# A post-norm decoder layer with eight experts: plain writes of expert rows to two places per token

## The chip, the core and the metric

The kernel runs on one core of one Trainium2 chip. The metric is device time in microseconds (us), the median over executions. TensorE (PE in the profile) multiplies matrices, VectorE (DVE) and ScalarE (ACT) do elementwise work, GpSimd (POOL) does small elementwise work and issues the indirect DMAs, and SyncE (SP) issues the plain DMAs. All DMAs run on 16 DMA engines.

## The reference

The layer has 4096 tokens (4 sequences of 1024) of width 256. Self-attention with a position bias, cross-attention and a feed-forward part follow each other, each added to its input and normalised. The change touches the feed-forward part only, so only that is shown:

```python
scores = jax.nn.softmax(xf @ Wg.T, axis=-1)                 # 8 experts
expert_weights, expert_indices = jax.lax.top_k(scores, K)   # K = 2
expert_weights = expert_weights / expert_weights.sum(-1, keepdims=True)
gates = (one_hot(expert_indices, E) * expert_weights[..., None]).sum(axis=1)
h1 = _lora_in(xf, W1, b1, A1, B1)       # 256 -> 512, low-rank part added
h3 = _lora_in(xf, W3, b3, A3, B3)
g = jax.nn.silu(h1) * h3
y_e = _lora_out(g, W2, b2, A2, B2)      # 512 -> 256
y = jnp.einsum('te,ted->td', gates, y_e)
x = _layernorm(x + y)
```

The kernel computes only the two chosen experts of each token. Each token so has two weighted expert rows, and its output row is the normalised sum of its residual row and these two.

## The kernel before, in words

The front and the self-attention fill the span up to about 600 us, the cross-attention with the routing that to about 818 us, and the experts the rest.

**Routing.** The tokens go through cross-attention in 8 chunks of 512 (`NCH`, `CH`; `TT` = 4 tiles of 128 rows per chunk). The finished rows of a chunk stand in SBUF in `x2_all`, 259 numbers per row: the 256 of the token, its number, its weight and the code of its first expert. SP also stores them to `y_sum` in DRAM (`keep_x2`, L1054). POOL writes each row twice into the DRAM list `sorted`, once for each chosen expert (L1176). VectorE makes the tables that cut the sorted rows into 71 tiles (`NT`) of at most 128 rows of one expert, in an order in which the rows of early chunks come first. Unused rows of a tile are padded with dummy rows.

**Experts.** Each of the 71 tiles goes through the engines in this way:

- POOL gathers its 128 rows from `sorted` (L2505, four buffers). SP copies its expert's two 256x512 matrices within SBUF, from the array of all experts to a ring of three (L2490, two DMAs of 512 KB per tile).
- TensorE turns the rows (L2551, two transposes), ScalarE copies them out (L2591), TensorE multiplies by both matrices (`hidden`, L2562, 32 matmuls), VectorE adds the biases (L2634), ScalarE applies SiLU (L2595), VectorE multiplies (L2643), TensorE multiplies by the third matrix (`out`, L2572, 8 matmuls), VectorE adds the bias (L2652).
- ScalarE multiplies by the token's weight (`weigh_out`, L2601) into one of two buffers `y`. It waits until the scatter two tiles before has landed (`y_stored`).
- POOL scatters the 128 rows to `y_sum` with an add at the destination (`scatter`, L2516). Two tiles may add to the same row, so each scatter waits until the one before has landed.

TensorE's order is written out: `hidden(s+1)`, the transposes of tile s+2, `out(s)`. On ScalarE the copy of the transposed rows of tile s+2 and SiLU of tile s+1 stand ahead of `weigh_out(s)`, and the copy for tile s+3 stands behind it. On POOL `gather(s+5)` stands ahead of `scatter(s)`.

**Output.** When the last tile that can hold rows of a chunk has landed, SP loads the chunk's 512 summed rows from `y_sum` back to `x2_all` (`load_rows`, L2468), VectorE takes the statistics (L2664) and moments (`spreads`, L2673 to L2680), POOL the roots (`roots`, L2527 to L2531), ScalarE normalises (L2606), and SP stores them (`store_rows`, L2475). For chunks 0 to 6 this is strewn among the tiles by the rule `at(s, behind)`; the last chunk's comes behind the last tile, with half of its rows normalised by VectorE (L2698).

## Time and profile before

| | us |
|---|---|
| median of 3 runs | 1255.95 |
| lowest, highest | 1247.1, 1269.84 |
| the profiled execution | 1263.46 |
| its span (first to last instruction) | 1261.7 |

The span is 1.8 us shorter than the profiled execution's own time. Busy time of the engines over the span: TensorE 1182.9 us (94%), VectorE 852.5 (68%), ScalarE 786.9 (62%), GpSimd 772.5 (61%). The profile puts an instruction's wait down to the event that released it; where an engine's order is fixed, a wait of one instruction holds up everything behind it on that engine. Matmul rows overlap each other, so a row of 32 matmuls of 3.73 us and the row behind it may share some time: the distance between two starts is the pace, not the sum of durations.

### The profile page before, as it was taken

The numbers are of one execution on the slowest core, as the hardware profiler recorded it, in microseconds if no ns is written. First come the engines' busy times: TensorE is split into PE (matmuls) and PEld (weight loads), VectorE is DVE, ScalarE is ACT, GpSimd is POOL, SyncE is SP. The second block draws the span as 40 slices with busy tenths as digits, with TensorE's granted clock in tenths as the row PEclk, the third lists the DMA queues.
The fourth block names the chain that finished last, engine by engine and source line by source line (L and its number), as shares of the span: only waits on it lengthen the run. The fifth ranks groups of instructions, "written<-read, shape, count | busy, mean of one in ns | idle before, by whom it ended". The sixth has DMA issues, their size and how long they took to land.

```text
span 1261.7 us, 28344 instructions
## 1 busy us (share of the span) xinstructions
PE 1182.9 (94%) x10786; PEld 681.7 (54%) x10786; DVE 852.5 (68%) x1548; ACT 786.9 (62%) x952; POOL 772.5 (61%) x512
## 2 busy tenths in 40 slices
PE   7999999999999999999999898879999999999991
PEld 3554333333333333332444443469999999988981
DVE  4456899899989998998558787624445554544542
ACT  4556999999999999999566666222223332222221
POOL 2235788888878888888266987634445544544442
PEclk9999999999999999999999999989999999999996
DMA  7797855495559544462477955667788887787862
GB/s 229 222 339 254 248 86 87 88 274 85 89 81 271 86 78 77 82 129 75 118 190 179 229 168 176 211 226 240 243 256 242 266 273 231 239 263 218 253 204 67
DMA packets 134080, 232.53 MB, mean 184 GB/s; under 512 B 31465, under 2 KB 80398, under 8 KB 133622
## 3 DMA queue, kind: packets, MB, share of 16 engines
q1 hardware_dynamic: 108456, 184.09, 50.2%
q0 software_dynamic: 20864, 35.61, 14.4%
q10 hardware_dynamic: 4622, 10.96, 2.8%
q8 instruction: 90, 1.47, 0.5%
q14 instruction: 48, 0.39, 0.1%
HBM read 103.88 MB, written 52.79 MB: 124 GB/s over the span
## 4 chain that ended last, share of the span: by engine, by line
PE 52%; DMA 16%; DVE 15%; issue 6%; ACT 5%; POOL 5%; ACTq 0%; SPq 0%; DVEq 0%; POOLq 0%
DMA y_sum<-stage,xp_place_of 15%; PE xp_ps_h L2562 10%; PE sa_o L729 9%; PE sa_sum L715 9%; DVE sa_probs L769 8%; PE xp_ps_y L2572 4%; PE qp_ps L319 4%; PE sa_factor L715 4%; PE qp_ps L346 2%; ACT sa_probs L795 2%; POOL sorted L1176 1%; ACT stage L2601 1%; DVE sa_o_out L747 1%; PE cb_misc L1361 1%; PE cb_l L1377 1%
## 5 line engine op out<-in xcount | busy, mean ns | idle before, releaser
L769 DVE TENSOR_TENSOR sa_probs<-sa_sum,sa_strips 128x1024 f32<-128x1024 f32 x352 | 413.2, 1219 | 42.3 <-PE sa_sum L715 41.6
L819 POOL TENSOR_TENSOR sa_probs<-sa_probs,sa_factors 128x1024 f32<-128x1024 f32 x160 | 383.2, 2395 | 93.4 <-ACT sa_probs L789 93.4
L795 ACT ACTIVATE sa_probs<-sa_probs 128x1024 f32<-128x1024 f32 (+1 forms) x256 | 342.6, 1382 | 0.0
L2562 PE MATMUL xp_ps_h<-arena,big 128*128 128x128 f32 x2272 | 268.5, 277 | 9.6 <-ACT arena L2591 8.9
L2562 PEld LDWEIGHTS xp_ps_h<-arena,big 128*128 128x128 f32 x2272 | 264.7, 193 | 19.4 <-ACT arena L2591 15.9
L729 PE MATMUL sa_o<-sa_probs,sa_v 128*17 128x512 f32 x2048 | 265.7, 594 | 0.8 <-POOL sa_probs L819 0.6
L2516 POOL DMA_INDIRECT y_sum<-stage,xp_place_of x71 | 114.2, 1609 | 189.4 <-ACT stage L2601 98.5
L715 PE MATMUL sa_sum<-sa_qk 97*32 97x512 bf16 x2816 | 201.0, 381 | 10.8 <-DVE sa_probs L769 4.0
L715 PEld LDWEIGHTS sa_sum<-sa_qk 97*32 97x32 bf16 x2816 | 63.2, 95 | 228.7 <-DVE sa_probs L769 130.1
L2601 ACT ACTIVATE stage<-arena,xp_weight_of 128x256 f32<-128x256 f32 x71 | 36.1, 508 | 210.2 <-DMA y_sum<-stage,xp_place_of 144.4
L789 ACT ACTIVATE sa_probs<-sa_factor 128x1024 f32<-128x1024 f32 x160 | 163.9, 1024 | 3.4 <-PE sa_factor L715 2.3
L2572 PE MATMUL xp_ps_y<-big,arena 128*128 x568 | 134.5, 380 | 1.3 <-DVE arena L2643 1.3
L2572 PEld LDWEIGHTS xp_ps_y<-big,arena 128*128 128x128 f32 x568 | 102.5, 190 | 12.6 <-issue 1.7
L715 PE MATMUL sa_factor<-sa_qk 97*32 97x512 bf16 x1280 | 97.9, 382 | 1.0 <-ACT sa_probs L789 0.7
L2505 POOL DMA_INDIRECT arena<-sorted,ro_row_of x71 | 73.0, 1028 | 39.4 <-issue 21.1
L2631 DVE CAST xp_place_of<-arena 128x1 uint32<-128x1 f32 x71 | 10.9, 154 | 117.3 <-PE xp_ps_h L2562 117.3
L729 PEld LDWEIGHTS sa_o<-sa_probs,sa_v 128*17 128x17 f32 x2048 | 55.8, 99 | 58.4 <-ACT sa_probs L795 3.8
L586 POOL TENSOR_TENSOR qp_parts<-qp_rest,qp_parts 128x512 bf16<-128x512 f32 x32 | 38.1, 1197 | 79.9 <-ACT qp_parts L390 79.9
L2643 DVE TENSOR_TENSOR arena<-arena 128x512 f32<-128x512 f32 x71 | 49.3, 694 | 54.7 <-ACT arena L2595 54.7
L2634 DVE TENSOR_TENSOR arena<-xp_ps_h,arena 128x1024 f32<-128x1024 f32 x71 | 86.2, 1215 | 0.0
L1555 ACT ACTIVATE big<-cb_l,arena 77x1024 f32<-77x1024 f32 x64 | 68.4, 1106 | 26.6 <-PE cb_l L1377 23.3
L1176 POOL DMA_INDIRECT sorted<-x_all,ro_place_u x64 | 65.3, 1020 | 22.4 <-issue 19.8
(258 smaller groups left out, 1242.0 us busy)
## 6 DMA issues: line engine op xcount, KB each, us to landing
big<-big SPq DMA_DIRECT2D x142, 512.0 KB, 3.7
sa_qk<-qstack SPq DMA_DIRECT2D x90, 128.0 KB
sa_qk<-kstack SPq DMA_DIRECT2D x90, 128.0 KB
sa_strips<-line SPq DMA_DIRECT2D x3, 3840.0 KB, 17.9
oT<-sa_o_out SPq DMA_DIRECT2D x32, 256.0 KB, 2.4
kstack<-qp_parts SPq DMA_DIRECT2D x48, 128.0 KB, 3.3
qstack<-qp_parts SPq DMA_DIRECT2D x48, 128.0 KB
sa_factors<-factor_line SPq DMA_DIRECT2D x3, 1920.0 KB, 22.0
```

What stands on the lines that cost most here:

```text
L715: last = nc.tensor.matmul(into[c * KEYS:(c + 1) * KEYS, a, :], k[m % 2][:, h, at:at + KEYS], q[m % 2][:, h, ih * CH:(ih + 1) * CH], start= ...
L729: last = nc.tensor.matmul(ps_o[n % 2][32 * h:32 * h + VW, :], v[m % 2][:, jt, VW * h:VW * (h + 1)], probs[s % RING][:, h, :], start=(jt == ...
L769: nc.vector.tensor_tensor(probs[s % RING][:, 2 * half:2 * half + 2, :], ps_sum[sums_before(s, half) % 2][:, :, :], strips[hg % 2][:, 2 * h ...
L789: nc.scalar.activation(probs[s % RING][:, 2:4, :], ps_factor[:, :, :], ACT.Exp, scale=0.25).then_inc(factor_exp, 1)
L795: nc.scalar.activation(probs[s % RING][:, 0:heads, :], probs[s % RING][:, 0:heads, :], ACT.Exp, scale=0.25).then_inc(exp_done, 1)
L819: nc.gpsimd.tensor_tensor(probs[s % RING][:, 2:4, :], probs[s % RING][:, 2:4, :], factors[hg % 2][:, :, c1 - CH:c1][:, :, ::-1], ALU.mult) ...
L1176: nc.gpsimd.indirect_dma_start(out=io["sorted"], out_offset=bass.IndirectOffsetOnAxis(ro["place_u"][:, tile, n:n + 1], 0), in_=x2_all[:, t ...
L2505: pool.indirect_dma_start(out=x[s % XRING][:, 0:ROW].bitcast(I32), out_offset=None, in_=io["sorted"], in_offset=bass.IndirectOffsetOnAxis( ...
L2516: pool.indirect_dma_start(out=io["y_sum"], out_offset=bass.IndirectOffsetOnAxis(place_of[:, s:s + 1], 0), in_=y[s % 2][:, :], in_offset=No ...
L2562: last = nc.tensor.matmul(ps_h[parity % 2][:, n, m * P:(m + 1) * P], w_now[s % WRING][:, n, k, m * P:(m + 1) * P], xT[parity % 2][:, k, :] ...
L2572: last = nc.tensor.matmul(ps_y[parity % 2][:, 0:D], g[parity % 2][:, k, :], w2[:, e, k, :], start=(k == 0), stop=(k == KH - 1))
L2634: nc.vector.tensor_tensor(h[i][:, :, :].rearrange("p n (m c) -> p (n m) c", c=P), ps_h[i][:, :, :].rearrange("p n (m c) -> p (n m) c", c=P ...
```

## The change

The two expert rows of a token no longer meet in DRAM. The list `y_two` has two rows per token, one for each chosen expert, and dummy rows; each scatter writes plainly, waits for no other scatter, and has three buffers instead of two (`DUMMIES`, `YRING` = 3). The place is computed from the token's number (now kept with 2048 added) and from whether this expert is the token's first choice. The residual rows stay in `x2_all`: the eight stores of L1054 and the zeroing of the dummy sums go. When a chunk's tiles have landed, SP loads both lists' 512 rows into a buffer `parts` (two DMAs of 512 KB; four of 256 KB for the last chunk), and VectorE adds the one and then the other onto `x2_all`. For chunks 0 to 6 the adds stand behind the bias of the tiles where statistics and moments stood before; the statistics come two tiles later, the moments directly behind them, and moments, roots and normalisation one tile later than before. Rows within a chunk are laid out as (tile, partition) instead of (partition, tile). Ahead of the first tile, the matrices of the second tile wait for the first tile's gathered rows; before, those of the third did.

```diff
+DUMMIES = 3
...
-def store_x2(eng, io, x2_all, c, done):
-
-    eng.dma_start(io["y_sum"][c * CH:(c + 1) * CH, :].rearrange("(t p) d -> p t d", p=P),
-                  x2_all[:, c * TT:(c + 1) * TT, 0:D]).then_inc(done, 16)
-
...
             load_routing_constants(sp, io, ro, consts_loaded)
-            sp.dma_start(io["sorted"][2 * E_ * T:2 * E_ * T + 2 * P, :], io["dummies"]).then_inc(dummies_stored, 16)
-            sp.dma_start(io["y_sum"][T:T + 2 * P, :], io["zeros"]).then_inc(dummies_stored, 16)
-
-            def keep_x2(c):
-                sp.wait_ge(normed2, TT * (c + 1))
-                store_x2(sp, io, x2_all, c, ro["x2_stored"])
+            sp.dma_start(io["sorted"][2 * E_ * T:2 * E_ * T + DUMMIES * P, :], io["dummies"]).then_inc(dummies_stored, 16)
...
 
-            keep_x2(4)
             load_w2(0)
-            keep_x2(5)
             load_w2(1)
             load_w2(2)
-            keep_x2(6)
             load_w2(3)
-            keep_x2(NCH - 1)
-            sp.wait_ge(dummies_stored, 32)
+            sp.wait_ge(dummies_stored, 16)
...
         WRING = 3
+        YRING = DUMMIES
         now = CrossSpace(big[:, 3 * WSIZE:])
         w_now = [now.take(P, 2, KT, HID) for i in range(WRING)]
+        parts = now.take(P, 2, TT, D)
...
-        y = [stage[:, i * D:(i + 1) * D] for i in range(2)]
+        y = [stage[:, i * D:(i + 1) * D] for i in range(2)] + [space.take(P, D) for i in range(2, YRING)]
...
-        y_stored = [sem(f"y_stored{i}") for i in range(2)]
+        y_stored = [sem(f"y_stored{i}") for i in range(YRING)]
...
             def load_rows(c):
-                tile = last_tile(c)
-                sp.wait_ge(y_stored[tile % 2], 16 * (tile // 2 + 1))
-                sp.dma_start(chunk_rows(c), io["y_sum"][chunk_of(c), :].rearrange("(p t) d -> p t d", t=TT)
-                             ).then_inc(rows_loaded[c % 2], 16)
+                tiles = last_tile(c) + 1
+                for i in range(YRING):
+                    sp.wait_ge(y_stored[i], 16 * ((tiles + YRING - 1 - i) // YRING))
+                if c >= 1:
+                    sp.wait_ge(stat_done, (TT + 5) * (c - 1) + 2)
+                for half in range(1 if c < NCH - 1 else 2):
+                    own = slice(0, TT) if c < NCH - 1 else slice(half * TT // 2, (half + 1) * TT // 2)
+                    for n in range(2):
+                        rows = io["y_two"][n * T + c * CH + own.start * P:n * T + c * CH + own.stop * P, :]
+                        sp.dma_start(parts[:, n, own, :], rows.rearrange("(t p) d -> p t d", p=P)
+                                     ).then_inc(biases_loaded if half else rows_loaded[n], 16)
 
             def store_rows(c):
                 sp.wait_ge(normed, TT * (c + 1) - (TT // 2 if c == NCH - 1 else 0))
                 if c == NCH - 1:
-                    sp.wait_ge(stat_done, NCH * (TT + 3) + TT // 2)
-                sp.dma_start(io["out"][chunk_of(c), :].rearrange("(p t) d -> p t d", t=TT), chunk_rows(c)
+                    sp.wait_ge(stat_done, NCH * (TT + 5) + 2 + TT // 2)
+                sp.dma_start(io["out"][chunk_of(c), :].rearrange("(t p) d -> p t d", p=P), chunk_rows(c)
                              ).then_inc(rows_stored, 16)
 
             for s in range(NT):
...
                 e = sp.value_load(tile_expert[0:1, s:s + 1], min_val=0, max_val=E_ - 1)
-                if s == WRING - 1:
+                if s == 1:
                     sp.wait_ge(x_loaded[0], 16)
                 if s >= WRING:
                     sp.wait_ge(h_ready, s - WRING + 1)
                 for n in range(2):
                     sp.dma_start(w_now[s % WRING][:, n, :, :], w13[n][:, e, :, :]).then_inc(w_loaded[s % WRING], 16)
 
-            for i in range(2):
-                sp.wait_ge(y_stored[i], 16 * ((NT + 1 - i) // 2))
             load_rows(NCH - 1)
             store_rows(NCH - 2)
             store_rows(NCH - 1)
...
                 pool.wait_ge(y_done, s + 1)
-                if s == 0:
-                    pool.wait_ge(ro["x2_stored"], 16 * NCH)
-                else:
-                    pool.wait_ge(y_stored[(s - 1) % 2], 16 * ((s - 1) // 2 + 1))
-                pool.indirect_dma_start(out=io["y_sum"], out_offset=bass.IndirectOffsetOnAxis(place_of[:, s:s + 1], 0),
-                                        in_=y[s % 2][:, :], in_offset=None, compute_op=ALU.add).then_inc(y_stored[s % 2], 16)
+                pool.indirect_dma_start(out=io["y_two"], out_offset=bass.IndirectOffsetOnAxis(place_of[:, s:s + 1], 0),
+                                        in_=y[s % YRING][:, :], in_offset=None).then_inc(y_stored[s % YRING], 16)
 
             pool.wait_ge(ro["tables_made"], 2)
...
                     scatter(s - 5)
-                    c = at(s - 5, last_tile(0) + 6)
+                    c = at(s - 5, last_tile(0) + 7)
                     if c is not None:
                         roots(c)
...
                 act.wait_ge(y_summed, s + 1)
-                if s >= 2:
-                    act.wait_ge(y_stored[s % 2], 16 * (s // 2))
-                nc.scalar.activation(y[s % 2][:, :], y_sum[s % 2][:, :], ACT.Copy, scale=weight_of[:, s:s + 1]).then_inc(y_done, 1)
+                if s >= YRING:
+                    act.wait_ge(y_stored[s % YRING], 16 * (s // YRING))
+                nc.scalar.activation(y[s % YRING][:, :], y_sum[s % 2][:, :], ACT.Copy, scale=weight_of[:, s:s + 1]).then_inc(y_done, 1)
 
             def normalise(c, tiles):
...
                 for half in range(2):
-                    c = at(s, last_tile(0) + 8 + half)
+                    c = at(s, last_tile(0) + 9 + half)
                     if c is not None:
                         normalise(c, (2 * half, 2 * half + 1))
-            normalise(NCH - 2, (2, 3))
+            normalise(NCH - 2, range(TT))
             normalise(NCH - 1, (0, 1))
 
...
                 dve.wait_ge(h_ready, s + 1)
-                nc.vector.tensor_copy(place_of[:, s:s + 1], x[s % XRING][:, D:D + 1]).then_inc(numbered, 1)
                 nc.vector.tensor_scalar(chosen_first[s % 2], x[s % XRING][:, D + 2:ROW], ro["code"][:, s:s + 1], 0.5,
                                         ALU.is_equal, ALU.subtract).then_inc(numbered, 1)
                 nc.vector.tensor_tensor(h[i][:, :, :].rearrange("p n (m c) -> p (n m) c", c=P),
                                         ps_h[i][:, :, :].rearrange("p n (m c) -> p (n m) c", c=P),
                                         b13[:, e, :].unsqueeze(2).to_broadcast([P, 2 * KH, P]), ALU.add).then_inc(biased, 1)
-                dve.wait_ge(numbered, 3 * s + 2)
+                dve.wait_ge(numbered, 3 * s + 1)
+                nc.vector.scalar_tensor_tensor(out=place_of[:, s:s + 1], in0=chosen_first[s % 2], scalar=-float(T),
+                                               in1=x[s % XRING][:, D:D + 1], op0=ALU.mult, op1=ALU.add).then_inc(numbered, 1)
                 nc.vector.tensor_scalar(weight_of[:, s:s + 1], chosen_first[s % 2], x[s % XRING][:, D + 1:D + 2], 0.5,
                                         ALU.mult, ALU.add).then_inc(numbered, 1)
...
 
-            def statistics(c):
-                dve.wait_ge(rows_loaded[c % 2], 16 * (c // 2 + 1))
-                for t in range(TT):
+            def add_part(c, n, after, own=slice(0, TT)):
+                if n == 1:
+                    dve.wait_ge(stat_done, after)
+                summed = nc.vector.tensor_tensor(chunk_rows(c)[:, own, :], chunk_rows(c)[:, own, :], parts[:, n, own, :], ALU.add)
+                done[0] += 1
+                summed.then_inc(stat_done, 1)
+                return done[0]
+
+            def statistics(c, after, tiles=range(TT)):
+                dve.wait_ge(stat_done, after)
+                for t in tiles:
                     last = counted(nc.vector.bn_stats(stats[c % 2][:, t, :], chunk_rows(c)[:, t, :]))
                 return last
...
                 if c is not None:
-                    stat_at = statistics(c)
+                    dve.wait_ge(rows_loaded[0], 16 * (c + 1))
+                    summed_at = add_part(c, 0, None)
                 c = at(s, last_tile(0) + 6)
                 if c is not None:
-                    spreads(c, stat_at)
-            spreads(NCH - 1, statistics(NCH - 1))
+                    dve.wait_ge(rows_loaded[1], 16 * (c + 1))
+                    summed_at = add_part(c, 1, summed_at)
+                c = at(s, last_tile(0) + 7)
+                if c is not None:
+                    spreads(c, statistics(c, summed_at))
+            for half in range(2):
+                own = slice(half * TT // 2, (half + 1) * TT // 2)
+                if half == 0:
+                    dve.wait_ge(rows_loaded[0], 16 * NCH)
+                    dve.wait_ge(rows_loaded[1], 16 * NCH)
+                else:
+                    dve.wait_ge(biases_loaded, 64)
+                summed_at = add_part(NCH - 1, 1, add_part(NCH - 1, 0, None, own), own)
+                stat_at = statistics(NCH - 1, summed_at, range(own.start, own.stop))
+            spreads(NCH - 1, stat_at)
             dve.wait_ge(offset_done, NCH)
             for t in range(TT // 2, TT):
```

SP's order at the start of the experts, before (`big<-big` is the copy of one matrix into the ring; ISA and TENSOR_LOAD rows read the tile's expert):

```order
L2484 TENSOR_LOAD ro_tile_expert [waits w13_added,tables_made]
L2484 ISA x2
L2490 ISA
L2490 DMA big<-big 128x1024
L2490 ISA
L2490 DMA big<-big 128x1024
L2484 TENSOR_LOAD ro_tile_expert
L2484 ISA x2
L2490 ISA
L2490 DMA big<-big 128x1024
L2490 ISA
L2490 DMA big<-big 128x1024
```

and with the change:

```order
L2474 TENSOR_LOAD ro_tile_expert [waits w13_added,tables_made]
L2474 ISA x2
L2480 ISA
L2480 DMA big<-big 128x1024
L2480 ISA
L2480 DMA big<-big 128x1024
L2474 TENSOR_LOAD ro_tile_expert
L2474 ISA x2
L2480 ISA [waits xp_x_loaded0]
L2480 DMA big<-big 128x1024
L2480 ISA
L2480 DMA big<-big 128x1024
```

The wait for the first gathered rows (`xp_x_loaded0`) now stands ahead of the third copy instead of the fifth.

VectorE's order at the end of the program, behind the bias of the last tile, before (`stage` holds the statistics):

```order
L2652 TENSOR_TENSOR arena<-xp_ps_y,arena 128x256
L2664 BN_STATS stage<-x_all 128x6 [waits xp_rows_loaded1]
L2664 BN_STATS stage<-x_all 128x6 x3
L2673 TENSOR_TENSOR stage<-stage 128x4 [waits xp_stat_done,xp_offset_done]
L2674 TENSOR_TENSOR stage<-stage 128x4x2
```

and with the change, from the bias of the last tile but one:

```order
L2637 TENSOR_TENSOR arena<-xp_ps_y,arena 128x256
L2657 BN_STATS stage<-x_all 128x6 [waits xp_stat_done]
L2657 BN_STATS stage<-x_all 128x6 x3
L2666 TENSOR_TENSOR stage<-stage 128x4 [waits xp_stat_done,xp_offset_done]
...
L2637 TENSOR_TENSOR arena<-xp_ps_y,arena 128x256
L2649 TENSOR_TENSOR x_all<-x_all,big 128x2x256 [waits xp_rows_loaded1,xp_rows_loaded0]
L2649 TENSOR_TENSOR x_all<-x_all,big 128x2x256 [waits xp_stat_done]
L2657 BN_STATS stage<-x_all 128x6 [waits xp_stat_done]
L2657 BN_STATS stage<-x_all 128x6
L2649 TENSOR_TENSOR x_all<-x_all,big 128x2x256 [waits xp_biases_loaded]
L2649 TENSOR_TENSOR x_all<-x_all,big 128x2x256 [waits xp_stat_done]
```

Chunk 6's statistics and moments now stand ahead of the last tile's bias, and the last chunk has two halves with two adds (L2649) and two statistics each (the second half's statistics follow).

GpSimd's order at the end, before:

```order
L2516 DMA y_sum<-stage,xp_place_of 4352x256 [waits xp_y_stored1,xp_y_done,xp_numbered]
L2527 TENSOR_TENSOR stage<-stage,ro_eps 128x4 [waits xp_normed,xp_var_done]
L2529 TENSOR_TENSOR stage<-stage,ro_exponent 128x4 [waits xp_rstd_done]
L2531 TENSOR_TENSOR stage<-stage 128x4 [waits xp_rstd_done]
L2516 DMA y_sum<-stage,xp_place_of 4352x256 [waits xp_y_stored0,xp_y_done,xp_numbered]
L2516 DMA y_sum<-stage,xp_place_of 4352x256 [waits xp_y_stored1,xp_y_done,xp_numbered]
```

and with the change:

```order
L2500 DMA y_two<-stage,xp_place_of 8576x256 [waits xp_y_done,xp_numbered]
L2511 TENSOR_TENSOR stage<-stage,ro_eps 128x4 [waits xp_normed,xp_var_done]
L2513 TENSOR_TENSOR stage<-stage,ro_exponent 128x4 [waits xp_rstd_done]
L2515 TENSOR_TENSOR stage<-stage 128x4 [waits xp_rstd_done]
L2500 DMA y_two<-stage,xp_place_of 8576x256 [waits xp_y_done,xp_numbered]
```

No scatter waits for another any more, and the roots of chunk 6 stand ahead of the last scatter, where before they stood ahead of the last but one.

## Rows read from the trace of the kernel before

**Rows 1.** Waits, 820 us to the end: waiting instruction <- releaser: total us, times, longest.

```profile
ACT stage L2601 <- DMA y_sum<-stage,xp_place_of: 144.4, 36, 6.6
POOL y_sum L2516 <- ACT stage L2601: 98.5, 34, 5.7
PEld xp_ps_h L2562 <- ACT arena L2591: 15.9, 18, 2.5
```

**Rows 2.** One line's instructions, L2516 (the scatters): ns min/median/max, then landing.

```profile
L2516 POOL DMA_INDIRECT y_sum<-stage,xp_place_of x71: 1548/1582/2084, 843.7 to 1244.9; - x71
...
DMA to landing us min/median/max: 3.7/4.8/8.1
```

**Rows 3.** Timeline of TensorE, tiles 2, 33 and 70: start us, us, instruction, count.

```profile
840.24 0.94 PE L2562 MATMUL xp_ps_h<-arena,big 128*128 128x128 f32 x7
...
1011.31 3.73 PE L2562 MATMUL xp_ps_h<-arena,big 128*128 128x128 f32 x32
...
1228.28 3.73 PE L2562 MATMUL xp_ps_h<-arena,big 128*128 128x128 f32 x32
```

**Rows 4.** Windows: stretch, length, busy us of five engines, PE clock, DMA share, GB/s.

```profile
820.00:822.00 2.00, 0.00 (x0) 0.00 (x0) 0.00 (x0) 0.00 (x0) 0.00 (x0) 0.85 1.03 380
...
950.00:1000.00 50.00, 50.00 (x381) 48.13 (x380) 26.58 (x70) 15.69 (x32) 25.23 (x21) 1.00 0.84 260
```

**Rows 5.** Timeline, start of the experts: start us, us, instruction, [idle before <- releaser].

```profile
816.50 12.20 SPq L2490 DMA_DIRECT2D big<-big  x6
...
817.90 0.96 POOL L1176 DMA_INDIRECT sorted<-x_all,ro_place_u  x1 [0.30 <-issue]
...
824.58 1.01 POOL L2505 DMA_INDIRECT arena<-sorted,ro_row_of  x1 [5.72 <-DMA sorted<-x_all,ro_place_u]
...
827.53 0.66 PE L2551 MATMUL xp_ps_x<-arena 128*128 128x128 f32 x2 [9.21 <-DMA arena<-sorted,ro_row_of]
...
834.65 3.81 PE L2562 MATMUL xp_ps_h<-arena,big 128*128 128x128 f32 x32 [0.52 <-issue]
```

**Rows 6.** One line's instructions, L2490 (matrix copies), 815 to 835 us: landing.

```profile
DMA to landing us min/median/max: 3.3/4.1/5.6
```

**Rows 7.** One line's instructions, L2505 (the gathers), whole span: landing.

```profile
DMA to landing us min/median/max: 2.7/3.6/7.5
```

**Rows 8.** The page's part 5: group x count, busy us, mean ns, idle before it.

```profile
L2643 DVE TENSOR_TENSOR arena<-arena 128x512 f32<-128x512 f32 x71 | 49.3, 694 | 54.7 <-ACT arena L2595 54.7
```

**Rows 9.** Instructions on the tile x_all: duration ns min/median/max, first and last start.

```profile
L1713 DVE TENSOR_TENSOR big<-big,x_all x8: 1225/1226/1273, 644.0 to 790.9; 128x1024 f32<-128x1024 f32 x8
```

**Rows 10.** Timeline, end of the program: start us, us, instruction.

```profile
1236.79 0.78 POOL L2527 TENSOR_TENSOR stage<-stage,ro_eps 128x4 f32<-128x4 f32 x1
1237.16 0.42 DVE L2652 TENSOR_TENSOR arena<-xp_ps_y,arena 128x256 f32<-128x256 f32 x1 [1.74 <-PE xp_ps_y L2572]
...
1238.78 0.19 POOL L2531 TENSOR_TENSOR stage<-stage 128x4 f32<-128x4 f32 x1
1239.57 0.51 ACT L2601 ACTIVATE stage<-arena,xp_weight_of 128x256 f32<-128x256 f32 x1 [3.61 <-DMA y_sum<-stage,xp_place_of]
...
1244.88 1.55 POOL L2516 DMA_INDIRECT y_sum<-stage,xp_place_of  x1 [3.02 <-DMA y_sum<-stage,xp_place_of]
1248.67 0.57 SPq L2468 DMA_DIRECT2D x_all<-y_sum  x1
...
1253.06 1.41 DVE L2664 BATCH_NORM_STATS2 stage<-x_all 128x6 f32<-128x256 f32 x4 [15.47 <-DMA x_all<-y_sum]
1254.57 0.17 DVE L2673 TENSOR_TENSOR stage<-stage 128x4 f32<-128x4 f32 x1
```

**Rows 11.** DMA queues, 1244.3 to 1248.66 us (one scatter alone): packets, MB, share of 16 engines.

```profile
q0 software_dynamic: 144, 0.13, 25.1%
```

**Rows 12.** DMA queues, 1257.9 to 1261.7 us (one 512 KB row store alone).

```profile
q1 hardware_dynamic: 528, 0.52, 38.9%
```

**Rows 13.** Timeline, 944 to 949 us: VectorE's product and a scatter side by side.

```profile
945.44 0.69 DVE L2643 TENSOR_TENSOR arena<-arena 128x512 f32<-128x512 f32 x1 [0.57 <-ACT arena L2595]
945.51 2.08 POOL L2516 DMA_INDIRECT y_sum<-stage,xp_place_of  x1 [3.14 <-DVE xp_weight_of L2638]
```

More of the change, by code:

```diff
@@ L1805, in _ @@
             nc.vector.memset(ro["before"][:, 0, :], 0.0)
-            step(nc.vector.tensor_copy(x2_all[:, :, D], ro["tokens"][:, :]))
+            step(nc.vector.tensor_scalar(x2_all[:, :, D], ro["tokens"][:, :], float(T // 2), None, ALU.add))
             dve.wait_ge(cc["rec_done"], B)
@@ L2047, in _ @@
                 sp.wait_ge(chunk_done, 1 + NCH)
[L2048 removed]
+                sp.dma_start(big[:, :], io["saved"]).then_inc(saved, 16)
                 sp.wait_ge(saved, 32)
[L2050 to L2051 removed]
                 sp.sem_inc(ended, 1)
@@ L2714, in decoder_layer @@
     scratch("rec", [H, T])
-    scratch("sorted", [2 * E_ * T + 2 * P, ROW], I32)
+    scratch("sorted", [2 * E_ * T + DUMMIES * P, ROW], I32)
     scratch("saved", [P, 4 * WSIZE])
-    scratch("y_sum", [T + 2 * P, D])
+    scratch("y_two", [2 * T + DUMMIES * P, D])
     io["out"] = io["out"].rearrange("b s d -> (b s) d")
@@ L2731, in decoder_layer @@
             ro = routing_space(nc, late)
-            ro |= {n: late.enter_context(nc.semaphore(n)) for n in ("chosen", "placed", "weighed", "weights_exp", "x2_stored",
+            ro |= {n: late.enter_context(nc.semaphore(n)) for n in ("chosen", "placed", "weighed", "weights_exp",
                                                                     "late_copied", "tables_made", "flag_set", "w13_added", "w2_loaded")}
```

13 lines of the change are left out of this document (3 added, 10 removed).

## The prediction

> **What bounds the kernel now.** I read the waits first, then the one line that most of them end at, then TensorE's pace, and last the start and the end of the expert stage row by row.
>
> The waits of the expert stage [rows 1] show ScalarE idle for 144.4 us in 36 waits until a scatter to `y_sum` had landed, and TensorE's weight loads held up 15.9 us by ScalarE's copies of the turned rows (L2591). These belong together: `weigh_out(s)` (L2601) stands ahead of the copy for tile s+3 on ScalarE, so while it waits for a landing, TensorE's next rows are late. The scatters are a chain of their own. Each takes 4.8 us to land in the median and 8.1 at most [rows 2], and the next one is issued only then. How much a step adds to the landing shows the last scatter [rows 10]: GpSimd was busy some 1.55 us with the one before and then idle 3.02 us until its landing, 4.6 us from start to start, where the shortest landing is 3.7 [rows 2]: 0.9 us more. So the chain's step is about 4.8 + 0.9 = 5.7 us.
>
> TensorE's own step is 5.52 us: `hidden` of tile 2 starts at 840.24 and that of tile 33 at 1011.31, 171.07 us for 31 tiles [rows 3], with TensorE busy 50.00 of 50 us at full clock [rows 4]. From there to tile 70 (1228.28) it takes 216.97 us for 37 tiles, 5.86 us each: the chain, which had fallen behind slowly, now sets the pace. That is what the change acts on. In the cross-attention before, none of the longer waits ends at the stores of the residual rows, and nothing waits for them before the first scatter.
>
> **The change, part by part.** Against the profiled execution's 1263.46 us (span 1261.7), which is 7.5 us above the median of the runs.
>
> *Stores of the residual rows gone.* Nine stores less on SP's queue (eight of rows, one of zeros). SP reaches the following waits early anyway, and the DMAs lay beside work that did not wait for them: 0. If that cover were wrong, it is a gain, not a loss.
>
> *Second tile's matrices behind the first rows.* At 816.50 SP issues the copies for two tiles, 4 x 512 KB, while GpSimd issues its last write to `sorted` at 817.90; that lands only when the first gather starts, at about 823.8 to 824.58 [rows 5], and from 820 to 822 the DMA engines are full at 380 GB/s [rows 4]. Without the second tile's 1.05 MB the queues are empty 1.05/0.380 = 2.8 us earlier, so the last write, the gather and the first `hidden` are too. Lower bound 0 (the write is late by its own backlog), upper 3.2 us: a gather's fastest landing is 2.7 us [rows 7], which would put it at 820.6. I take 2.8, since the queues are full in just this stretch. The price: those matrices start when the first rows have landed (827.5 before, 824.7 then), with 0.5 us between the two issues, and land within 5.6 us at worst [rows 6], at 830.8. TensorE wants them at 834.65 - 2.8 = 831.9. Hidden, with 1 us to spare in the worst case; without that cover, each us late is a us lost, once. TensorE's clock had halved while it was idle (0.85 in 820 to 822, [rows 4]); I leave that as it is.
>
> *The scatters.* No scatter waits for another; `weigh_out(s)` waits for scatter s-3. A landing of 4.8 us (8.1 at most) against three steps of 16.6 us is covered. Then TensorE's pace holds to the end: 68 steps from tile 2 to 70 of 5.518 us are 375.2 instead of 1228.28 - 840.24 = 388.0: -12.8. This is the full gain and its upper bound; the lower bound is 0 (next part).
>
> *What now stands in the way of that pace.* VectorE gets two adds per chunk, 128x1024 with both inputs in SBUF: 1226 ns [rows 9], in tiles where it had 1.41 us of statistics and about 0.7 us of moments (five operations like that at 1254.57, [rows 10]) before; and in a third tile statistics and moments together, 2.1 us. VectorE is busy 26.58 of 50 us [rows 4], some 2.9 of each 5.52. With 2.1 us it stays below 5.52. The place of the row is computed by one more input (128x1) in place of a cast, behind the bias instead of ahead of it: nothing on the way to SiLU. SP's `store_rows(c-1)` now waits for a normalisation one tile later and holds up the row loads and the matrices queued behind it by some 4 us (an estimate from the order: one tile less the slack it had); the matrices are issued three tiles ahead (over 13 us) and land in 4.1 [rows 6]; the row loads are wanted two tiles later. The DMA engines: a 512 KB row transfer costs 38.9% of 16 x 3.8 us = 23.7 us of engine time [rows 12], one more per chunk; an adding scatter of 128 KB costs 25.1% of 16 x 4.36 = 17.5 [rows 11], three times as much per byte. If a plain one costs what rows cost, 5.9, eight of them save 93; if it saves nothing, the share goes from 0.84 [rows 4] up by 23.7/(16 x 44) = 0.03. Either way below 1. I take 0.
>
> *The end.* From the start of `hidden(70)` (H = 1228.28) to its last scatter (1244.88) it took 16.6 us, to the row load (1248.67) 20.4, to the moments (1254.57) 26.3 [rows 10]. With the change: the bias of tile 70, H + 8.9, has chunk 6's statistics and moments ahead of it (2.1 us in 1.74 us of idle time): done at H + 9.7, weighed (0.51) at H + 10.3. Chunk 6's roots stand ahead of the last scatter on GpSimd and begin when the moments are done, H + 9.3; they take 1236.79 to 1238.97, 2.2 us, and 0.5 to the next issue: the scatter starts at H + 12.0. Its landing: 3.7 with the add [rows 2], 2.7 the fastest gather [rows 7]; I take 3.1, as the generation of descriptors shrinks from 1.55 [rows 10] to about 1.0 [rows 5]. Row loads at H + 15.2; the second of the first pair is issued 0.57 later and lands in the 4.4 us that the one load took (1248.67 to 1253.06): H + 20.2. Each half then costs two adds of 694 ns [rows 8] (128x512) and two statistics of 0.35, with gaps about 2.4 us; the second pair lands meanwhile: moments at H + 25.0. That is -1.3 us against 26.3; -3.5 if the smaller loads and the scatter land faster, +1 if not.
> The Trainium skill ("DMA: Bandwidth & Descriptors", section "Anatomy of one DMA — SWDGE (gpsimd) path") gives a DMA issued from GpSimd a fixed 2.0 us and 436 GB/s; by it the last scatter would land in 2.3 us plus about 1.0 us of descriptors, an estimate of 3.3 us from that page, and the sum would be 0.2 us longer. No row here shows a plain indirect write landing alone.
>
> The sum: -2.8 - 12.8 - 1.3 = -16.9, 1246.6 us for an execution like the profiled one. The median of the runs is 7.5 us lower. The part of the kernel that can differ from run to run by DMA landings is just the chain that goes, so I do not carry all of that over: halfway is 1246.6 - 3.75, about **1243 us**.
>
> **The rivals.**
>
> *The pace stays* at 5.7 us because another wait takes the chain's place (a late gather, VectorE's adds). Against it: the first 31 tiles ran at 5.52 with all of these present but the adds. Then only start and end remain: 1263.46 - 4.1 = 1259.4, for the median some 1255. Chance 0.10.
>
> *Slower: the adds hold up GpSimd.* VectorE's product with two SBUF inputs ran from 945.44 and the scatter from 945.51, and that scatter took 2.08 us where the median is 1.58 [rows 13, 2]: half a us lost beside an operation of 0.69. An add of 1.23 us could cost about 1.1, and it falls behind the bias, where the scatter is due. If all 16 adds, and the products of each second tile with 0.5, were paid on the path, that is 16 x 1.1 + 35 x 0.5 = 35 us against 16.9: 1282, for the median some 1277. It decides only once GpSimd has no slack. It is busy 25.23 of 50 us [rows 4], 2.8 of 5.52 per tile, and a plain scatter takes less. Chance 0.04.
> The Trainium skill ("SBUF — State Buffer", section "Who interferes with whom") says that VectorE with two SBUF inputs and a GpSimd instruction that reads SBUF exclude each other for the whole instruction. By that rule the adds are worse than their own 1226 ns; the rows 13 agree that there is a loss, of 0.5 us.
>
> *The second tile's matrices are late* by more than they save: at most 2 or 3 us, once. It moves the forecast within its range; chance 0.2 within the main case.
>
> *The scatter's wait was not the cause*, and ScalarE's 144 us are idle time without cost. Against it: TensorE's step changes from 5.52 to 5.86 just where these waits begin. Then -4 us as in the first rival; counted there.
>
> **How the numbers follow.** The forecast case (0.86) gives 1239 (all of the 7.5 us carried over) to 1247 (none), and the bounds of start and end add -2.6 and +5. Medians of few runs move by half the spread shown, 22.7 us, in the worst case. So the range is 1230 to 1257; it takes in the first rival. What a measurement of this kernel can tell from no change is about 2%, 25 us. Faster by more than that needs under 1231: 0.12. Slower, over 1281: 0.03. Within: 0.85.
>
> **What would show it.** Right: `hidden` starts 5.52 us apart up to tile 70, ScalarE's L2601 waits for no landing, first `hidden` at about 826, last scatter 12 us after H, moments 25 after H. Wrong: steps above 5.6 us in tiles with adds (VectorE); the second `hidden` waiting for matrices; a DMA share near 1; scatters well over 1.6 us on GpSimd beside adds.

## The result, and the profile after

The changed kernel takes 1249.16 us in the median (1246.42 to 1252.63, 20 runs), the kernel before 1257.88 (1247.1 to 1269.84, 20 runs): 8.7 us less by the medians. The ratio is 0.9952, with a 95% interval of 0.9929 to 0.9975; it leaves out executions more than 1.5% above a kernel's fastest, which are five of before and none of after, so it shows less than the medians do. Forecast was 1243 against a median of 1255.95, 13 us less; the new median lies 6.8 us below that one and 8.7 below the one measured beside it, inside the range, but half to two thirds of what was forecast. What changed most is the spread: 22.7 us before, 6.2 us after, with the fastest executions within 0.7 us of each other.

The profiled execution of after took 1250.33 us (span 1248.5), that of before 1263.46 (1261.7). The chain that ended last (the page's part 4, shares of the span by engine; in before PE 52%, DMA 16%) and the waits from 820 us on (as in [rows 1]) of after:

```profile
PE 68%; DVE 15%; issue 5%; POOL 4%; ACT 4%; DMA 3%; SPq 0%; DVEq 0%; ACTq 0%; POOLq 0%
```

```profile
POOL arena L2493 <- DVE xp_weight_of L2623: 109.4, 64, 6.8
...
ACT stage L2585 <- DVE arena L2637: 86.3, 48, 2.6
POOL y_two L2500 <- ACT stage L2585: 71.6, 42, 4.5
```

No engine of the tile loop waits for a scatter's landing any more: `weigh_out` (L2585) waits for VectorE's sum, as it should. The scatter's own line, with a row for each of the two arrays its three buffers lie in, and its landing (as in [rows 2]), and TensorE's tiles 2, 33 and 70 (as in [rows 3]):

```profile
L2500 POOL DMA_INDIRECT y_two<-stage,xp_place_of x48: 969/983/1027, 846.2 to 1229.5; - x48
L2500 POOL DMA_INDIRECT y_two<-arena,xp_place_of x23: 969/984/1000, 857.0 to 1220.9; - x23
...
DMA to landing us min/median/max: 2.4/3.2/5.7
```

```profile
842.79 3.73 PE L2546 MATMUL xp_ps_h<-arena,big 128*128 128x128 f32 x32
...
1013.86 3.73 PE L2546 MATMUL xp_ps_h<-arena,big 128*128 128x128 f32 x32
...
1218.03 3.73 PE L2546 MATMUL xp_ps_h<-arena,big 128*128 128x128 f32 x32
```

375.24 us for 68 tiles, 5.518 each, against 388.04 before. The windows (as in [rows 4]) show TensorE without a gap, and the DMA engines empty from about 824 us until the first gather:

```profile
820.00:822.00 2.00, 0.60 (x6) 0.19 (x2) 0.00 (x0) 1.02 (x1) 0.96 (x1) 1.00 0.85 320
824.00:826.00 2.00, 0.00 (x0) 0.00 (x0) 0.00 (x0) 0.00 (x0) 0.00 (x0) 0.50 0.08 25
826.00:828.00 2.00, 0.00 (x0) 0.00 (x0) 0.00 (x0) 0.00 (x0) 0.75 (x1) 0.50 0.00 0
950.00:1000.00 50.00, 50.00 (x384) 48.14 (x383) 29.48 (x67) 15.73 (x32) 21.94 (x21) 1.00 0.74 270
```

The start of the experts (as in [rows 5]) and the end (as in [rows 10]):

```profile
820.19 0.96 POOL L1171 DMA_INDIRECT sorted<-x_all,ro_place_u  x1 [0.30 <-issue]
827.25 0.99 POOL L2493 DMA_INDIRECT arena<-sorted,ro_row_of  x1 [6.10 <-DMA sorted<-x_all,ro_place_u]
...
831.32 2.07 PE L2546 MATMUL xp_ps_h<-arena,big 128*128 128x128 f32 x8 [0.47 <-ACT arena L2575]
```

```profile
1228.24 0.51 ACT L2585 ACTIVATE stage<-arena,xp_weight_of 128x256 f32<-128x256 f32 x1 [2.57 <-DVE arena L2637]
...
1229.55 1.03 POOL L2500 DMA_INDIRECT y_two<-stage,xp_place_of  x1 [0.50 <-issue]
1232.07 1.92 SPq L2458 DMA_DIRECT2D big<-y_two  x4
1234.04 11.55 SPq L2465 DMA_DIRECT2D out<-x_all  x2
1235.69 1.42 DVE L2649 TENSOR_TENSOR x_all<-x_all,big 128x512 f32<-128x512 f32 x2 [7.48 <-DMA big<-y_two]
...
1239.43 1.42 DVE L2649 TENSOR_TENSOR x_all<-x_all,big 128x512 f32<-128x512 f32 x2 [1.54 <-DMA big<-y_two]
...
1241.74 0.17 DVE L2666 TENSOR_TENSOR stage<-stage 128x4 f32<-128x4 f32 x1
```

Between the two profiled executions the difference adds up: the last write to `sorted` starts 2.29 us later (817.90 to 820.19), it takes 0.4 us more to the first gather and 0.1 less from there to tile 2, the 68 tiles take 12.80 us less, and the end from `hidden(70)` (H) on 2.95 less (33.42 to 30.47): -13.2. So the pace did in this pair exactly what was forecast. The question is why the medians moved by less.

### The profile page after: what moved, and what is told of

It reads as the page before. It is cut to its first block, busy times and chain, and to the rows that moved or that the text cites. A ratio compares the mean times of both kernels' runs of the same rounds, so it can differ in the third digit from the quotient of the medians.

```text
span 1248.5 us, 28384 instructions
## 1 busy us (share of the span) xinstructions
PE 1177.8 (94%) x10786; PEld 682.3 (55%) x10786; DVE 873.5 (70%) x1566; ACT 793.0 (64%) x952; POOL 744.1 (60%) x512
## 4 chain that ended last, share of the span: by engine, by line
PE 68%; DVE 15%; issue 5%; POOL 4%; ACT 4%; DMA 3%; SPq 0%; DVEq 0%; ACTq 0%; POOLq 0%
PE xp_ps_h L2546 20%; PE xp_ps_y L2556 10%; PE sa_sum L716 9%; PE sa_o L730 9%; DVE sa_probs L770 8%; PE sa_factor L716 4%; PE qp_ps L320 4%; ACT sa_probs L796 2%; POOL sorted L1171 1%; PE qp_ps L347 1%; PE xp_ps_x L2535 1%; DVE sa_o_out L748 1%; PE cb_misc L1345 1%; PE cb_l L1361 1%; PE cb_misc L1325 1%
## 5 line engine op out<-in xcount | busy, mean ns | idle before, releaser
L716 PE MATMUL sa_sum<-sa_qk 97*32 97x512 bf16 x2816 | 200.3, 380 | 11.7 <-DVE sa_probs L770 4.8
L2493 POOL DMA_INDIRECT arena<-sorted,ro_row_of x71 | 88.9, 1253 | 123.0 <-DVE xp_weight_of L2623 109.4
L2500 POOL DMA_INDIRECT y_two<-stage,xp_place_of x48 | 47.4, 987 | 78.9 <-ACT stage L2585 71.6
L2615 DVE TENSOR_SCALAR stage<-arena,ro_code 128x1 f32<-128x1 f32 x71 | 15.2, 214 | 110.5 <-PE xp_ps_h L2546 107.7
L2575 ACT ACTIVATE arena<-xp_ps_x 128x256 f32<-128x256 f32 x71 | 27.3, 384 | 96.5 <-PE xp_ps_x L2535 96.2
L2579 ACT ACTIVATE arena<-arena 128x512 f32<-128x512 f32 x71 | 44.8, 631 | 62.3 <-DVE arena L2617 62.3
L2585 ACT ACTIVATE stage<-arena,xp_weight_of 128x256 f32<-128x256 f32 x48 | 24.4, 508 | 86.3 <-DVE arena L2637 86.3
```

The costliest lines, as they stand in the source:

```text
L716: last = nc.tensor.matmul(into[c * KEYS:(c + 1) * KEYS, a, :], k[m % 2][:, h, at:at + KEYS], q[m % 2][:, h, ih * CH:(ih + 1) * CH], start= ...
L2493: pool.indirect_dma_start(out=x[s % XRING][:, 0:ROW].bitcast(I32), out_offset=None, in_=io["sorted"], in_offset=bass.IndirectOffsetOnAxis( ...
```

## The experiments

**Before, profiled again** (three more executions, kernel unchanged).

> The kernel before, unchanged, for a second profile. Theory (a chain on the edge): TensorE's step is 5.52 us until the adding scatters fall behind, then 5.7 to 5.9; where this happens differs from execution to execution, so the time lies anywhere from 1247 to 1270 us, and it is 1247 to 1250 plus the sum of what the steps exceed 5.52, within 2 us. Rival (the profile shown was typical): the scatters fall behind at tile 33 to 36 again. For the cross-attention: the last write of rows to the sorted list starts at 817.9 within 1 us if the 2.3 us by which it came later in the changed kernel are the change's, or differs by 1 to 3 us if they are chance.

> The kernel before, unchanged, profiled a third time. Theory (near-critical chain): the adding scatters that wait for each other need about as long for a step (landing 4.3 to 4.8 us and 0.9 us to the next issue) as TensorE needs for a tile (5.52 us), so an execution either keeps up (TensorE steps of 5.52 us to the last tile, last scatter about 12 us after the last hidden product, 1247 to 1251 us) or falls behind at some tile and pays 0.2 to 0.5 us for each tile after it (1252 to 1273 us). The time of this execution should be 1249 us plus what its steps lost against 5.52 us, and ScalarE should wait for landings only where steps were lost. Rival (the time differs elsewhere, in the parts ahead of the first gather, or in the end): steps of 5.52 us whatever the time, and the difference in another stretch.

> The kernel before, unchanged, profiled a fourth time, for the same question as the run ahead of it: theory, 1249 us plus the sum of what the steps lost against 5.52 us, anywhere from 1247 to 1273 us; rival, the steps are 5.52 us and another stretch differs.

They took 1249.04, 1252.36 and 1275.55 us. This table splits the span of every profile (us, from the timelines; "to gather" is from the start of the last write to `sorted` to the first gather):

| kernel | last write | to gather | hidden(2) | 2 to 70 | H to end | span |
|---|---|---|---|---|---|---|
| before, first profile | 817.90 | 6.68 | 840.24 | 388.04 | 33.42 | 1261.7 |
| before, second | 819.56 | 6.80 | 841.78 | 375.25 | 30.17 | 1247.2 |
| before, third | 821.74 | 6.78 | 843.96 | 375.25 | 31.39 | 1250.6 |
| before, fourth | 827.62 | 6.54 | 849.99 | 390.96 | 32.85 | 1273.8 |
| after | 820.19 | 7.06 | 842.79 | 375.24 | 30.47 | 1248.5 |
| after, again | 823.72 | 7.00 | 846.37 | 375.25 | 29.78 | 1251.4 |

In the second profile the old kernel keeps up with TensorE to the last tile, at the speed of the new one, and there is nothing for the change to gain in the tiles. Its tiles 2 and 70, and all that ScalarE's `weigh_out` waited for:

```profile
841.78 3.73 PE L2562 MATMUL xp_ps_h<-arena,big 128*128 128x128 f32 x32
...
1217.03 3.73 PE L2562 MATMUL xp_ps_h<-arena,big 128*128 128x128 f32 x32
```

```profile
ACT stage L2601 <- DVE arena L2652: 133.3, 71, 2.5
```

In the fourth it falls behind from tile 29 on. TensorE's tiles there, and the waits of that execution from 820 us on:

```profile
993.47 3.73 PE L2562 MATMUL xp_ps_h<-arena,big 128*128 128x128 f32 x32
999.49 3.84 PE L2562 MATMUL xp_ps_h<-arena,big 128*128 128x128 f32 x32 [0.34 <-ACT arena L2591]
...
1016.64 3.84 PE L2562 MATMUL xp_ps_h<-arena,big 128*128 128x128 f32 x32 [0.33 <-ACT arena L2591]
```

```profile
ACT stage L2601 <- DMA y_sum<-stage,xp_place_of: 178.3, 45, 5.6
```

A step of 6.02 us instead of 5.52 (993.47 to 999.49), and the same wait as in [rows 1]; the second profile has no such wait. The median landing of the scatters goes with it: 4.3 and 4.5 us where the kernel kept up, 4.8 and 4.8 where it did not. The next scatter starts 0.79 us later in the median of each profile (the prediction supposed 0.9), so the chain's step is 5.1 to 5.6 us against 5.52: near enough to equal that an execution goes either way.

The chain paces the scatters in all four executions, not only in the late ones: 65 or 66 of the 70 that follow another start within 0.85 us of that one's landing. A late scatter costs nothing at first. From tile 17 to 34 the scatters start 5.57 and 5.62 us apart in the second and third profile, 5.80 and 6.04 in the first and fourth. The scatter of tile 34 then starts 17.5 and 18.2 us behind its `hidden`, and never more than 19.6 for any tile, against 21.3 and 23.4, and the latter two lose steps from tile 40 and 29 on. Why landings take longer in one execution than in another isn't shown.

The rival is true in part: the fourth execution also lost 7.8 us ahead of the first gather, with the granted clock at 0.88 from 750 to 790 us where the second had 1.00. That part lies ahead of the first scatter, so it isn't the chain's. The third profile (0.0 us lost in the tiles, 1.2 in the end) is late ahead of the gather too.

**The adding taken away, the chain kept.** Edit to before:

```
- in_=y[s % 2][:, :], in_offset=None, compute_op=ALU.add).then_inc(y_stored[s % 2], 16)
+ in_=y[s % 2][:, :], in_offset=None).then_inc(y_stored[s % 2], 16)
```

> The kernel before with its scatters writing plainly instead of adding, each still waiting for the one before to have landed; one expert row and the residual row of each token are lost. Theory (a chain on the edge): a plain landing takes 3.2 us in the changed kernel, with 0.9 from landing to the next start the chain's step is 4.1 us, under TensorE's 5.52, so the pace is 5.52 to tile 70 and the time 1247 to 1252 us, ratio 0.992 to 0.996, with a spread of runs of some 6 us instead of 23. Rival (the waiting as such costs): ScalarE's waits for landings stay and the time stays near 1257, spread 20 us.

1246.89 us (1244.58 to 1249.09, 12 runs), ratio 0.9928 (0.9903 to 0.9952); 375.25 us for tiles 2 to 70:

```profile
842.34 3.73 PE L2562 MATMUL xp_ps_h<-arena,big 128*128 128x128 f32 x32
...
1217.59 3.73 PE L2562 MATMUL xp_ps_h<-arena,big 128*128 128x128 f32 x32
```

The spread is gone with the chain still there. The end is short too: 26.9 us from H on, where the second profile of before has 30.2 and after 30.5. The row load is issued at H + 14.2 here and H + 14.0 in after, where that profile of before has H + 17.1, but the moments come at H + 19.8 here and H + 23.7 in after: plain scatters win some 3 us in the end, and loading and adding two lists costs after 4 us there.

**The chain taken away, the adding kept.** Edit to after (shortened; the stores and the zeroing of the dummy rows are put back, and the first scatter waits for them):

```
+ for half in range(2): sp.dma_start(io["y_two"][...], x2_all[...])   # per chunk
- in_=y[s % YRING][:, :], in_offset=None).then_inc(...)
+ in_=y[s % YRING][:, :], in_offset=None, compute_op=ALU.add).then_inc(...)
```

> The changed kernel with its scatters adding at the destination, still without waiting for each other; the residual rows are first stored to both lists, so they count three times in the output. Theory (a chain on the edge): without the chain the 4.8 us of landing are covered by three tiles, the pace stays 5.52 us and the time is that of the changed kernel plus 1 to 2 us for the last scatter, 1249 to 1252. Rival (the adds load the DMA engines): the DMA share is back at 0.80 to 0.87 and the pace breaks, 1255 to 1260 us.

1251.51 us (1248.86 to 1253.89, 12 runs), ratio 0.9979 (0.9957 to 1.0002); 375.78 us for tiles 2 to 70, although GpSimd needs 1.58 us for each scatter again:

```profile
842.07 3.73 PE L2561 MATMUL xp_ps_h<-arena,big 128*128 128x128 f32 x32
...
1217.85 3.73 PE L2561 MATMUL xp_ps_h<-arena,big 128*128 128x128 f32 x32
```

The spread is gone with the adding still there.

**Both put back into after.** The kernel just told, and each scatter waits for the one before it:

```
+ if s >= 1:
+     pool.wait_ge(y_stored[(s - 1) % YRING], 16 * ((s - 1) // YRING + 1))
```

> The kernel after with its scatters adding at the destination, as in the run that added, and each scatter waiting in addition until the one before it has landed, as in the kernel before; three result buffers stay, and the residual rows are stored to both lists and counted three times in the sum. Without the wait the same kernel took 1251.5 us (1248.9 to 1253.9). Theory (the chain of adding scatters is near-critical, whatever the number of buffers): about 1257 us, with single executions from 1248 to 1275 us, and TensorE steps over 5.52 us from some tile on. Rival A (it is the two buffers that cost, since ScalarE then waits for a landing): about 1251.5 us and a spread of 5 us, as without the wait. Rival B (neither; the adding itself costs, by its transfers): again 1251.5 us.

1271.16 us (1270.47 to 1272.51, 6 runs), ratio 1.0111 (1.0070 to 1.0151). That is 20 us more than without the wait, and here in every run. Of this, the profile loses 1.9 us ahead of tile 2, where no scatter waits yet, 11.7 us in tiles 2 to 70 (387.43) and 6.9 us in the end (38.16 from H on), since the last scatter starts at H + 18.9:

```profile
1231.44 3.73 PE L2563 MATMUL xp_ps_h<-arena,big 128*128 128x128 f32 x32
...
1250.31 1.60 POOL L2517 DMA_INDIRECT y_two<-stage,xp_place_of  x1 [1.25 <-ACT x_all L2607]
```

Three buffers don't help: ScalarE hardly waits (3.9 us in all), but GpSimd, which waits in the chain, issues the next gather behind it, and TensorE waits for gathered rows (4.3 us of weight loads' waits name them, of the 11.7 lost). So rivals A and B fall. Why this kernel falls behind every time and before only in some executions isn't shown; its landings (median 4.7 us) are those of before, and its DMA share (0.81 to 0.83 from 1030 to 1180 us) lies between those of the fourth profile of before (0.77 to 0.79) and of the second, which kept up (0.84 to 0.85).

**The chain put on plain scatters.** The same two lines, on after itself.

> The kernel after with its plain scatters each waiting until the one before it has landed. Theory (near-critical means the sum of landing and issue against TensorE's tile: a plain scatter lands after 3.2 us and GpSimd's next can follow 1 us behind, 4.2 us in all and far under 5.52): 1249 us as without the wait, steps of 5.52 us. Rival (any chain on landings costs, since GpSimd waits in it and the gathers behind it come late): 1255 to 1271 us, as the adding kernel with its chain, which took 1271 us.

1249.1 us (1247.95 to 1254.09, 10 runs), ratio 0.9947 (0.9913 to 0.9982); 375.25 us for tiles 2 to 70, landing 3.6 in the median of the 24 scatters for which the trace has one. So waiting in a chain is free where landing and next start take about 4.5 us, and cost 18.5 us in tiles and end where they took 5.5, with TensorE at 5.52. What the change needed were the plain writes; that the waits went as well gained nothing that shows.

**The second tile's matrices as before.** Edit to after:

```
- if s == 1:
+ if s == WRING - 1:
```

> The changed kernel with the matrices of the third tile, not the second, waiting for the first gathered rows, as before. Prediction's theory (full DMA queues delay the last write to the sorted list): the write lands 2.8 us later, time 1252. New theory (that write is late by GpSimd's own generation of descriptors, some 2 us for each write issued every 1.27 us): from the start of the last write to the first gather 6.5 to 7.1 us as in both profiles, time 1249 within 1 us.

1248.74 us (1245.2 to 1251.12, 12 runs), ratio 0.9936 (0.9909 to 0.9963); from the last write to the first gather 6.81 us:

```profile
821.45 0.96 POOL L1171 DMA_INDIRECT sorted<-x_all,ro_place_u  x1 [0.30 <-issue]
828.26 0.99 POOL L2493 DMA_INDIRECT arena<-sorted,ro_row_of  x1 [5.85 <-DMA sorted<-x_all,ro_place_u]
```

Undone, this part of the change changes nothing that shows, neither in that stretch (7.06 and 7.00 us in after) nor in the time.

**The first tile's matrices held back as well.** Edit to after:

```
- if s == 1:
+ if s == 0:
```

> The kernel after with the first tile's matrices too held back until the first tile's rows have been gathered, so that no copy of matrices is on the way beside the last writes to the sorted rows. Theory (GpSimd, which makes the addresses of each indirect write, sets when the last write lands; the DMA engines have long gone idle by then): from the start of the last write to the first gather 6.5 to 7.1 us, as in all profiles so far, and the first hidden product later by the load of the matrices that is no longer covered, 2 to 4 us, so 1251 to 1253 us. Rival (the forecast's own: full DMA queues delay the last write): 3.5 to 5 us from the last write to the first gather, and 1248 to 1251 us.

1252.01 us (1250.59 to 1254.0, 10 runs), ratio 0.9954 (0.9922 to 0.9986). The timeline of its start:

```profile
819.17 0.96 POOL L1171 DMA_INDIRECT sorted<-x_all,ro_place_u  x1 [0.30 <-issue]
...
824.31 0.99 POOL L2493 DMA_INDIRECT arena<-sorted,ro_row_of  x1 [4.18 <-DMA sorted<-x_all,ro_place_u]
...
827.20 12.57 SPq L2480 DMA_DIRECT2D big<-big  x8
```

5.14 us, where the other profiles have 6.31 to 7.06: my theory, that only GpSimd's making of addresses counts, missed by 1.4 us, and no row shows the 2 us for each write that it supposed. The rival's 3.5 to 5 us is nearer, though not its time. So the forecast's mechanism is real, but for the first tile's copies: in this one profile without them the stretch is 1.2 to 1.9 us shorter. They are issued 1.1 to 1.4 us ahead of the last write in both kernels; the second tile's, issued behind them, cost the writes nothing. What then remains, 5.14 us with DMA shares of 0.41 and below from 817 to 824 us, is the writes' own. The price is paid behind, as expected: the first `hidden` starts at 833.03, 13.9 us after the last write where it is 11.1 in after.

**The end of after.** Two edits, held against after on the same chip:

```
  load_rows(NCH - 1)
+ sp.wait_ge(biases_loaded, 64)          # late store, and in "both"
  store_rows(NCH - 2)
...
- if c is not None:                      # in "both"
+ if c is not None and c < NCH - 2:
      roots(c)
+ roots(NCH - 2)
  roots(NCH - 1)
```

> The kernel after, unchanged, on the same chip as the three variants of it that follow. Expected 1249 us (1246 to 1253), TensorE steps of 5.52 us to the last tile; it is what the variants are held against.

> The kernel after with the store of the second to last chunk held back until all four row loads of the last chunk have landed. In the profile of after that store (512 KB) is issued 0.1 us behind the last of these loads, and the second half of the rows lands 3.7 us after the first half though issued 1 us after it. Theory (the store and the loads share the DMA engines): the second adds start at the end of the first statistics, 1 to 1.5 us sooner, and the kernel takes 1 to 1.5 us less than after. Rival (the loads are as slow by themselves, four of 256 KB): second adds as now, no gain, 0 to -0.3 us.

> The same, and GpSimd issues the last scatter ahead of the three small operations for the second to last chunk's roots, which stand between the last two scatters now (1227.46 to 1229.05 us in the profile of after, the last result being ready at 1228.75). Theory: the last scatter goes 0.7 to 0.8 us sooner and everything behind it too, so 0.7 us less than the variant with the late store, about 2 us less than after. Rival (the second to last chunk's normalisation, now later, holds up ScalarE or the store and meets the loads): no gain over the late store, or a loss up to 1 us.

After took 1249.84 us (12 runs: eleven from 1247.28 to 1253.15, and one of 1258.58 in which the mean granted clock was 0.978 instead of 0.986 to 0.989), the late store 1249.89 (12), both 1249.05 (12), with ratios to before of 0.9968 (0.9932 to 1.0003), 0.9955 (0.9923 to 0.9987) and 0.9952 (0.9921 to 0.9982). The profile of the late store shows the forecast gain: the second adds start right behind the first statistics,

```profile
1234.79 1.42 DVE L2650 TENSOR_TENSOR x_all<-x_all,big 128x512 f32<-128x512 f32 x2 [7.33 <-DMA big<-y_two]
1236.24 0.75 DVE L2658 BATCH_NORM_STATS2 stage<-x_all 128x6 f32<-128x256 f32 x2
1237.11 6.16 SPq L2465 DMA_DIRECT2D out<-x_all  x2
1237.12 1.42 DVE L2650 TENSOR_TENSOR x_all<-x_all,big 128x512 f32<-128x512 f32 x2
```

2.33 us behind the first, where it is 3.74 in the profile of after and 3.12 in that of after again. From H to the end it takes 28.91 us, against 30.47 and 29.78 in after, and 29.4 to 30.0 in the three other variants with plain scatters to two lists. The moved roots gave nothing more (28.91 again): the last scatter starts 0.75 us after the last result is ready (1229.40 to 1230.15), where it was 0.80 in after, so the roots stood in time that the issue takes anyway. A gain of about 1 us in a stretch isn't visible in times that differ by 5 to 11 from run to run, so no version here is shown to beat after.

## Why the prediction was half right

- **The bound and its cause: right.** The chain of adding scatters held up ScalarE and so TensorE. Only with chain and adding together is anything lost; taking away either one restores 5.52 us (5.53 with the adding kept). The chain's step is a little shorter than the forecast's 5.7 us: 4.8 + 0.8.
- **The pace, -12.8 us: right in the pair of profiles, wrong as a step of the median.** This is the step that failed. The forecast took one execution in which the chain had fallen behind as typical, got 1246.6 us for its like, and then took off half of the 7.5 us by which the median lay lower, although that distance was the chain's doing for the most part. The loss is a draw: 0, 0, 12.8 and 15.7 us in tiles 2 to 70 of four profiles, and up to 3.3 us in the end. What the median gains is its distance from an execution that keeps up. Two of before took 1249.04 and 1252.36 us, which makes 8.8 and 5.5 us from 1257.88, and 8.7 were measured. Taking nothing off would have left 1246.6, 9.4 us less than the listed median; some luck would have been in that, since the -4.1 us of start and end in it hold only against the late execution or not at all. The prediction named only the chain as a part that differs from run to run; the start differs too: the last write to `sorted` starts from 817.90 to 827.62 us in six profiles of the two kernels. The list of times of before gave a hint: its lowest, 1247.1, is about the profiled execution without its losses (1263.46 - 12.8 - 2.95 = 1247.7, the 2.95 known only afterwards), and the forecast lay below it.
- **The second tile's matrices, -2.8 us: wrong.** Measured +0.4 from the last write to the gather, and nothing when undone. The full DMA engines of [rows 4] were seen rightly, but not whose copies cost the last write time: the first tile's. The lower bound, 0, was the value.
- **The end, -1.3 us: -2.95 against the first profile, but -1.6 to +0.3 against the two executions of before that keep up** (31.39 and 30.17, against 30.47 and 29.78). The scatter came at H + 11.5 (forecast 12.0), landed in 2.5 us (3.1), the first adds came at H + 17.7 (20.2), the moments at H + 23.7 (25.0): the loads landed 1.4 us sooner than supposed, and the second half gave 1.2 of what was ahead by then back, late by the store beside it, as the late store showed. The Trainium skill ("DMA: Bandwidth & Descriptors", section "Anatomy of one DMA — SWDGE (gpsimd) path") has 2.0 us and 436 GB/s for such a DMA, an estimate of 2.3 us for 128 KB, and of 3.3 us with the descriptors as the forecast added them. The trace agrees with the first: the quiet last scatter took 2.5 us from its start to the row load, descriptors included.
- **What stands in the way, 0: right.** VectorE is busy 29.48 of 50 us, the DMA share fell to 0.74. A plain scatter alone (1229.5 to 1232.1 us) shows as

```profile
q0 software_dynamic: 48, 0.13, 14.1%
```

  14.1% of 16 x 2.6 us are 5.9 us of engine time, as supposed, a third of the 17.5 of [rows 11], with a third of the packets.
- **The slower rival, adds that hold up GpSimd: did not come.** The longest scatter took 1.03 us, but it wasn't put to the test either: no scatter of the profile ran beside an add. The 2.08 us of [rows 13] was the longest of 71 in before; 55 of them ran beside the product and took 1.58 us in the median, like the others. What met VectorE instead were the gathers: 65 of 71 now run beside the product, at 1.29 us in the median of all 71 for 1.00 before, inside GpSimd's slack (21.94 of 50 us). The Trainium skill ("SBUF — State Buffer", section "Who interferes with whom") has an operation of VectorE with two inputs in SBUF and a GpSimd instruction that reads SBUF exclude each other. The trace agrees for the gathers, which mostly start 0.25 us into the 0.69 us of product and lose 0.3, and not for most scatters of before.

## What to carry to other kernels

Where a serial chain takes about as long as the engine it feeds, one profile is one draw: take the lowest of the listed times, ask whether the kernel without the suspected loss comes out just there, and forecast the gain as the median's distance from it. Removing such a chain buys less in the median than the profile of a late execution promises, but it removes most of the spread (22.7 us to 6.2). Shortening the chain's step may do as well as cutting it, as the plain scatters left in their chain show. And full DMA engines say nothing yet of whose bytes delay a transfer: here the copies issued just ahead of it did and those behind them didn't, so ask for the order of issue before counting the bytes that go.

## What the hardware showed unexpectedly

- An adding scatter of 128 KB costs GpSimd 1.58 us and 144 packets, a plain one 0.98 us and 48; landed 3.6 us at the fastest against 2.4.
- GpSimd's writes to `sorted` are issued every 1.27 us. From the start of the last to the gather behind it 5.1 us pass even with no matrix copy on the way, against 2.5 us from the quiet last scatter to the row load. That the making of addresses lags behind the issue is a guess, not shown.
- One execution of before, of 35 in the last comparison, took 6071.65 us. Nothing in these runs explains it.
